# Second stage of a MetaFormer layer: per-token statistics by one instruction kind, and another order of transfers and copies

**Profiler page.** The page is one execution under the profiler, slowest core; times in us unless marked ns, Lnnn a source line. Parts: engine busy times, 40 slices in busy tenths (PEclk is TensorE's granted clock), DMA queues, the critical chain, the costliest instruction groups (busy, mean ns, idle before and its releaser), DMA issues. The chain is left out here.

```text
span 845.9 us, 14017 instructions
## 1 busy us (share of the span) xinstructions
PE 696.3 (82%) x4374; PEld 484.3 (57%) x4374; DVE 661.4 (78%) x1843; ACT 546.1 (65%) x1179; POOL 466.6 (55%) x324
## 2 busy tenths in 40 slices
PE   1898899999998278778898889887677878999995
PEld 0544444444444178767777777776455634777773
DVE  4788899989986200699999899898999865688884
ACT  0687888888887356667877777775455443555552
POOL 1287888887886400567777777777777730000000
PEclk9999999999999779999999999999888989999997
DMA  6178999999999987699999999996889879788843
GB/s 160 51 199 244 276 258 270 273 269 255 280 277 313 340 291 315 249 350 363 311 383 402 387 319 387 402 393 209 299 298 307 314 248 365 283 304 303 303 156 131
DMA packets 185883, 243.94 MB, mean 288 GB/s; under 512 B 6988, under 2 KB 138316, under 8 KB 178124
## 3 DMA queue, kind: packets, MB, share of 16 engines
q1 hardware_dynamic: 184908, 242.31, 84.8%
q10 hardware_dynamic: 896, 0.69, 0.3%
HBM read 142.32 MB, written 100.66 MB: 287 GB/s over the span
## 5 line engine op out<-in xcount | busy, mean ns | idle before, releaser
L665 PE MATMUL psum<-w_proj,rows_turned 64*128 64x320 f32 x1024 | 193.7, 478 | 27.4 <-DVE x_centred L543 9.5
L665 PEld LDWEIGHTS psum<-w_proj,rows_turned 64*128 64x128 f32 x1024 | 82.6, 187 | 118.9 <-DVE x_centred L543 33.3
L622 ACT ACTIVATE two_gates<-psum,small 128x192 f32<-128x192 f32 x352 | 125.2, 418 | 28.1 <-PE psum L665 25.4
L1112 PE MATMUL psum<-wide 128*128 128x128 f32 x832 | 100.9, 281 | 20.1 <-ACT wide L1200 20.1
L1112 PEld LDWEIGHTS psum<-wide 128*128 128x128 f32 x832 | 98.5, 198 | 20.9 <-issue 20.7
L963 ACT ACTIVATE squares<-psum 128x128 f32<-128x128 f32 x280 | 70.7, 277 | 61.1 <-PE psum L943 60.3
L1424 POOL TENSOR_TENSOR centred<-big,small 128x512 f32<-128x512 f32 x64 | 65.3, 1042 | 74.7 <-DVE small L1328 74.7
L943 PE MATMUL psum<-squares,v_t 128*128 128x128 f32 x560 | 100.3, 299 | 3.0 <-DVE squares L1015 1.0
L1151 PEld LDWEIGHTS psum<-w_out,turned 128*128 128x128 f32 x512 | 67.6, 211 | 50.9 <-ACT turned L1221 49.9
L1413 POOL TENSOR_TENSOR x_centred<-x,small 128x1024 f32<-128x1024 f32 x32 | 60.8, 1901 | 65.0 <-DVE small L1310 65.0
L1151 PE MATMUL psum<-w_out,turned 128*128 128x128 f32 x512 | 71.8, 299 | 26.4 <-ACT turned L1221 26.4
(11 more groups left out here) (151 smaller groups left out, 1430.8 us busy)
## 6 DMA issues: line engine op xcount, KB each, us to landing
x_in<-in_x SPq DMA_DIRECT2D x64, 512.0 KB, 6.1
pair<-ab_scratch SPq DMA_DIRECT2D x26, 1024.0 KB, 9.9
wide<-ab_scratch SPq DMA_DIRECT2D x22, 1024.0 KB, 11.9
x_in<-g_scratch SPq DMA_DIRECT2D x32, 512.0 KB, 7.4
x_scratch<-x SPq DMA_DIRECT2D x32, 512.0 KB, 7.6
wx_scratch<-wide SPq DMA_DIRECT2D x30, 512.0 KB, 10.8
g_scratch<-two_gates SPq DMA_DIRECT2D x22, 512.0 KB, 7.0
ab_scratch<-x SPq DMA_DIRECT2D x11, 1024.0 KB, 6.3
```

The lines of the kernel that those rows point to most:

```text
L622: last = act.activation(gates[u % 3][:, r, par * GATES:(par + 1) * GATES], psum[:, bank + par, par * 2 * C:par * 2 * C + GATES], ACT.Sigmo ...
L665: last = pe.matmul(psum[:, bank + par, 0:PROJ], rows_turned[rows, u % 2, r, :], w_proj[rows, weight_places[par]], start=True, stop=True)
L1112: last = pe.matmul(psum[:, q, c * P:(c + 1) * P], a_rows[:, q, 2 * c + par, :], b_ring[s][:, 4 * q + c, par], start=par == 0, stop=par == 1)
```

**Timings so far.**

- median of 3 runs: 850.29 us (846.86 to 851.53)
- the profiled execution: 847.67 us, span 845.9 us
- TensorE busy: 696.3 us (82%)
- VectorE busy: 661.4 us (78%)
- ScalarE busy: 546.1 us (65%)
- GpSimd busy: 466.6 us (55%)
- DMA, mean over the span: 288 GB/s
- mean granted TensorE clock: 0.953

**Task.**

```python
# first part, x -> x + conv(_ln_c(x))
z = layer_norm(pair_representation, ln_pair_g, ln_pair_b)
A = sigmoid(z @ gate1_w + gate1_b) * (z @ linear1_w + linear1_b)
B = sigmoid(z @ gate2_w + gate2_b) * (z @ linear2_w + linear2_b)
A = A * m; B = B * m
G = sigmoid(z @ gate_w + gate_b)
vals = einsum('bikc,bjkc->bijc', A, B)
out = G * (layer_norm(vals, ln_out_g, ln_out_b) @ out_w + out_b) * m
# second part, t -> t + ffn(_ln_t(t)), with t the 65,536 tokens of 64 channels
Wx = einsum('bti,hi->bth', x, W)
Wx = batch_norm(Wx)                 # mean and variance over all tokens
yt = sigmoid(wx_t + yt @ V.T)       # step by step along the tokens
...
```

**Patch.** VectorE gets mean and variance of a token out of one statistics instruction for every two tokens (16 in a step, over 128 values each; the tokens are interleaved so that the even and the odd values are two tokens), for the products and for the sum alike. The four reductions, the two scalings to a mean, and ScalarE's two squarings go, and the inverse root is taken in the same step as the statistics. GpSimd scales before it subtracts, and VectorE's list has another order. SyncE issues operand a of two groups ahead as soon as it is laid in rows, b, the gate and x each behind a wait of its own, and stores a projected block one step sooner. ScalarE lays the first half of the next operand in rows between its two copies of the products, instead of at the start of the next step.

```diff
@@ -737,8 +731,9 @@
         a_rows = wide[:, 4096:6144].rearrange("p (g f i) -> p g f i", g=2, f=CG)
         a_in_rows = sem("a_in_rows")
         vals = big[:].rearrange("p (s j c) -> p s j c", s=2, c=C)
-        v_sums, v_neg, x_sums, x_neg = (small[:, 2 * n:2 * n + 2, :] for n in range(4))
-        sums2_vx = small[:, 8:10, :]
+        stats_vx = small[:, 0:12, :].rearrange("p a b -> p (a b)")
+        stats = stats_vx.rearrange("p (s a r f) -> p s a r f", s=2, a=2, f=6)
+        moments = stats_vx.rearrange("p (s a g f) -> p s a g f", s=2, a=2, f=3)
         var_vx, once_vx, twice_vx = (psum[:, 7, n * 2 * GRP:(n + 1) * 2 * GRP] for n in range(3))
         copy_vx, y_vx = (small[:, n:n + 2, :].rearrange("p a b -> p (a b)") for n in (12, 16))
         root_vx = small[:, 18:22, :].rearrange("p (s a) g -> p s a g", s=2)
@@ -1031,20 +1026,24 @@
                     load_a(sp, n, first_ld[n % FIRST])
                     load_b(sp, n, first_ld[n % FIRST])
 
-                sp.wait_ge(quad_done, 2 * (NCG - FIRST) + 2)
-                load_a(sp, NCG, a_ld[a_slot(NCG)])
+                for n in (NCG, NCG + 1):
+
+                    sp.wait_ge(a_in_rows, 2 * (n - FIRST) + 2)
+                    load_a(sp, n, a_ld[a_slot(n)])
 
                 def body(it0, u0, products):
                     t = UM * it0 + u0
-                    if products and t + NCG + 1 < NB:
-                        n = t + NCG + 1
+                    n = t + NCG + 1
+                    if products and n < NB and not b_is_there(n):
 
                         sp.wait_ge(quad_done, 2 * (n - 2) + 2)
-                        if not a_is_there(n):
-                            load_a(sp, n, a_ld[a_slot(n)])
-                        if not b_is_there(n):
-                            load_b(sp, n, b_ld[b_slot(n)])
-                    it, u = lag(it0, u0, 7, UM)
+                        load_b(sp, n, b_ld[b_slot(n)])
+                    n = t + NCG + 2
+                    if products and n < NB and not a_is_there(n):
+
+                        sp.wait_ge(a_in_rows, 2 * (n - 2) + 2)
+                        load_a(sp, n, a_ld[a_slot(n)])
+                    it, u = lag(it0, u0, 6, UM)
                     if exists(it, u, UM, NB):
                         e = UM * it + u
                         sp.wait_ge(wx_kept, 2 * e + 2)
@@ -1054,12 +1053,15 @@
                     if exists(it, u, UM, NB):
                         e = UM * it + u
 
+                        after(sp, gated, e - 1)
+                        sp.sem_inc(taken, 1)
+                        sp.dma_start(x_in[:, 2 + u, :].rearrange("p (h f) -> p h f", h=2),
+                                     block_tokens(g_d, image_half(e), token_rows(e))).then_inc(x_ld2[u], 16)
+
                         after(sp, x2_ready, e - 1)
                         sp.sem_inc(taken, 1)
                         sp.dma_start(x_in[:, u, :].rearrange("p (h f) -> p h f", h=2),
                                      block_tokens(x[0], image_half(e), token_rows(e))).then_inc(x_ld2[u], 16)
-                        sp.dma_start(x_in[:, 2 + u, :].rearrange("p (h f) -> p h f", h=2),
-                                     block_tokens(g_d, image_half(e), token_rows(e))).then_inc(x_ld2[u], 16)
                     it, u = lag(it0, u0, 2, UM)
                     if exists(it, u, UM, NB):
                         e = UM * it + u
@@ -1208,10 +1210,9 @@
                         if n + 1 < NCG:
                             lay_in_rows(n + 1, q, (n + 1) % FIRST, first_ld[(n + 1) % FIRST], 32 * ((n + 1) // FIRST) + 32)
 
+                lay_in_rows(NCG, 0, a_slot(NCG), *a_loaded(NCG))
+
                 def body(it0, u0, more):
-                    if more:
-                        n = UM * it0 + u0 + NCG
-                        lay_in_rows(n, 0, a_slot(n), *a_loaded(n))
                     it, u = lag(it0, u0, 2, UM)
                     if exists(it, u, UM, NB):
                         e = UM * it + u
@@ -1242,32 +1243,22 @@
                         after(act, wx_done, 2 * e - 2)
                         act.activation(x2_turned[:, u, :], psum[:, 2:4, :].rearrange("p a b -> p (a b)"),
                                        ACT.Copy).then_inc(x_turned, 1)
-                    it, u = lag(it0, u0, 3, UM)
-                    if exists(it, u, UM, NB):
-                        e = UM * it + u
-                        act.wait_ge(x_centred, e + 1)
-
-                        after(act, x_sum2, e)
-                        act.activation(squares[:, 1, :], x2_centred[:, u, :], ACT.Square).then_inc(x_squares, 1)
-                    it, u = it0, u0
-                    if exists(it, u, UM, NB):
-                        e = UM * it + u
-                        act.wait_ge(v_centred, e + 1)
-                        after(act, v_sum2, e)
-                        act.activation(squares[:, 0, :], centred[:, u, :], ACT.Square).then_inc(v_squares, 1)
                     if more:
 
                         t = UM * it0 + u0
                         after(act, v_centred, (t // NCG) * NCG)
-                        for q in range(2):
-                            keep(t + NCG, q)
+                        keep(t + NCG, 0)
+                        n = t + NCG + 1
+                        if n < NB:
+                            lay_in_rows(n, 0, a_slot(n), *a_loaded(n))
+                        keep(t + NCG, 1)
                 over_steps(act, body)
                 act.activation(tiny[0:C, 1:2], tiny[0:C, 2:3], ACT.Sigmoid)
                 run_sigmoids(act, main_sig, warm)
 
             @block.vector
             def _(dve):
-                dve.memset(sums2_vx, 1.0).then_inc(roots, 1)
+                dve.memset(stats_vx, 1.0).then_inc(roots, 1)
                 dve.wait_ge(roots, 1)
 
                 def body(it0, u0, more):
@@ -1275,21 +1266,21 @@
                     def deviations(first, last):
 
 
-                        if isinstance(t, int) and not 1 <= t < NB + 4:
+                        if isinstance(t, int) and not t < NB + 3:
                             return
-                        base = CHM * (t - 1) + 1
+                        base = CHM * t + 1
                         if first == 0:
-                            after(dve, x_sum2, t - 3 if not isinstance(t, int) else min(t - 3, NB))
-                            after(dve, v_sum2, t if not isinstance(t, int) else min(t, NB))
-
-                            after(dve, v_normed, t - 2 if not isinstance(t, int) else min(t - 2, NB))
-                            after(dve, x_normed, t - 5)
-                            dve.tensor_scalar(var_vx, sums2_vx.rearrange("p a g -> p (a g)"), V_SCALE / C, EPS * V_SCALE,
-                                              ALU.mult, ALU.add).then_inc(roots, 1)
+                            after(dve, x_stats, ROWS * (t - 2 if not isinstance(t, int) else min(t - 2, NB)))
+                            after(dve, v_stats, ROWS * (t + 1 if not isinstance(t, int) else min(t + 1, NB)))
+
+                            after(dve, v_normed, t - 1 if not isinstance(t, int) else min(t - 1, NB))
+                            after(dve, x_normed, t - 4)
+                            dve.tensor_scalar(var_vx, moments[:, u0].rearrange("p a g f -> p (a g) f")[:, :, 2],
+                                              V_SCALE / C, EPS * V_SCALE, ALU.mult, ALU.add).then_inc(roots, 1)
                         rsqrt_in_psum(dve, roots, base + 1, var_vx, once_vx, twice_vx, copy_vx, y_vx,
                                       root_vx[:, u0].rearrange("p a g -> p (a g)"), max(first, 1), last)
 
-                    def sum_x2(h):
+                    def stats_x2(h):
 
                         it, u = lag(it0, u0, 3, UM)
                         if exists(it, u, UM, NB):
@@ -1298,18 +1289,11 @@
                                 dve.wait_ge(x2_ready, e + 1)
 
                                 after(dve, x_centred, e - 1)
-                            half = slice(h * ROWS, (h + 1) * ROWS)
-                            dve.tensor_reduce(x_sums[:, u, half], groups(x2[:, u, :])[:, half, :], AX_X,
-                                              ALU.add).then_inc(x_sum, 1)
-
-                    def mean_x2():
-
-                        it, u = lag(it0, u0, 3, UM)
-                        if exists(it, u, UM, NB):
-                            dve.wait_ge(x_sum, 2 * (UM * it + u) + 2)
-                            dve.tensor_scalar(x_neg[:, u, :], x_sums[:, u, :], -1.0 / C, None, ALU.mult).then_inc(x_mean, 1)
-
-                    def sum_vals(h):
+                            for r in range(4 * h, 4 * h + 4):
+                                dve.bn_stats(stats[:, u0, 1, r, :], x2[:, u, r * P:(r + 1) * P].rearrange(
+                                    "p (t c) -> p c t", t=2)).then_inc(x_stats, 1)
+
+                    def stats_vals(h):
                         it, u = it0, u0
                         if exists(it, u, UM, NB):
                             e = UM * it + u
```

(101 more changed lines are left out.)

**Predicted.** VectorE was taken to bound the second stage's steps; 10 us from the first 24 steps and 14 us from the last sum to 24 us, less 1 or 2 perhaps given back by the third stage: 827 us, range 813 to 843.

**After the run.** New time over old: 0.9412, so faster.

| | before | after |
|---|---|---|
| median | 848.58 us (4 runs, 843.3 to 851.53) | 798.88 us (4 runs, 795.67 to 800.34) |
| ratio, 95% interval | | 0.9412 (0.9368 to 0.9457) |
| span of the profiled execution | 845.9 us | 795.9 us |
| VectorE busy | 661.4 us | 612.7 us |
| ScalarE busy | 546.1 us | 487.1 us |

The kernel became 5.9% faster, 50 us, where 23 us were forecast, and the time lies under the range.

What follows compares the result with a forecast made beforehand.

Steps and rivals of the forecast that it cites:

- VectorE bounds the steps: Second stage: VectorE, busy 73.96 of 80 us and later 38.87 of 40, sets the step of about 10.4 us.
- 1.6 us less of VectorE's time in a step: Second stage, per step: reductions (5.1 us) and two small scalings (about 0.3) go, 16 statistics instructions add 3.8 us.
- The steps with products go only to about 10.0 us, 24 x 0.4 = 10 us: First 24 second-stage steps: TensorE's 9.2 us and DMA at 0.99, 368 GB/s, limit the saving to 10 us.
- The earlier store helps there: First 24 second-stage steps: storing sooner helps, as ScalarE waits 11.0 us in 160 for the store.
- The last steps go to 9.1 us, 13 x 1.1 = 14 us: Last 12 to 14 second-stage steps, without products: GpSimd comes next at about 8.0 us a step; 14 us saved.
- The third stage may give back 1 or 2 us: Third stage: its first loads have less time, which may cost 1 or 2 us of the 24 us sum.
- The strongest way to a slower kernel: Second stage: DMA already binds, new order delays later transfers, VectorE-GpSimd loop lengthens; 10.8 us steps, about 862 us; slower 0.07.

**Why the prediction was wrong.**

The main cause of the measured 50 us is that two limits of nearly the same height were taken away together. Before, a step of the second stage with products took 10.52 us, and two things held it near there. One was VectorE's own work, 10.05 us. The other was a loop through the queue of transfers, about 10.5 us: all six transfers of a step were issued in a burst after VectorE's last instruction, and the operands and the store landed 10 to 13 us later (medians from 400 to 560 us). With the new statistics alone the kernel took 839.6 us (these steps 10.46 us), with the new order of transfers and copies alone 832.4 us (10.06 us), and with both 798.9 us (9.49 us), beside 847 to 849 us before. With only SyncE's transfers put back into the changed kernel it took 845.8 us, no gain at all.

**"VectorE bounds the steps" was only half of it.** With the order alone VectorE was busy 79.18 of 80 us and the steps were 10.05 us, so its work did hold them from below. But the steps before took 10.52 us, and with the statistics alone they still took 10.46 us: the next limit did not stand behind VectorE, it stood beside it. VectorE's small idle times before the batch statistics (8.7 us in 160, waiting for ScalarE, which in turn waited 11.0 us for the store) were its trace.

**"1.6 us less of VectorE's time in a step" was right in size, by two errors that cancel.** A step in which VectorE never waits went from 10.05 us (with the order alone) to 8.52 us, so 1.5 us less. The 16 new instructions came to 3.3 us and not 3.8. But the six reductions had not held VectorE for the 5.1 us of their durations: each next instruction began 0.08 us before the record of the last one ended, and from start to start they came to 2 x 1.13 + 4 x 0.60 = 4.7 us. And the ten small instructions of the inverse root, which ran between the reductions at about 0.1 us each, now partly follow each other at 0.22 us.

**"The steps with products go only to about 10.0 us, 24 x 0.4 = 10 us" was the step that failed.** They went to 9.49 us in the mean. From block 2 to 22 that saved 20.5 us, another 4.5 us came from block 0 to 2 and 2.2 us before block 0: 27.2 us in place of 10. The 10.0 us rested on reading a DMA share of 0.99 at 368 GB/s as a ceiling, with TensorE's 9.2 us and some waiting in front of it. The same transfers then ran at 415 GB/s with a share of 1.03. The share counts the time in which packets are under way, and says little on how much more would go through: it was 0.97 at 361 GB/s and 1.01 at 405 GB/s over the steps with products. The page of the kernel before already had more, in its 22nd of 40 slices of 21 us, 402 GB/s:

```profile
GB/s 160 51 199 244 276 258 270 273 269 255 280 277 313 340 291 315 249 350 363 311 383 402 387 319 387 402 393 209 299 298 307 314 248 365 283 304 303 303 156 131
```

Where the ceiling is, a run of the changed kernel with one matmul of every pair of the products left out shows: TensorE's work fell from 118.4 to 96.0 us over 13 blocks and the rate stayed at 415 GB/s.

The Trainium skill, in "DMA: Bandwidth & Descriptors", section "Where 436 GB/s comes from", puts the ceiling of the 16 ports that lead into SBUF, onto which a core's 16 DMA engines are joined, at 435 GB/s; the trace agrees, as the 415 GB/s held over 120 us stay under it, at 95%. The same section says that the HBM side binds transfers to and from SBUF at about 358 GB/s; the trace does not agree, as this core, alone at work, held 415. By the Trainium skill's "Perfetto Trace Analysis", section "Roofline", a core that runs alone may go over its share of 358, up to about 120% of it, and with that the trace agrees (415 / 358 = 116%).

**"The earlier store helps there" was right but far too small.** It was counted inside those 10 us. With only the store put back one step the kernel took 823.2 us, 24 us more (between 16 and 30); with all transfers put back it took 845.8 us, 47 us more. These 47 us are no gain of the transfers by themselves: on the old statistics, transfers and laying together gave 14.4 us, since VectorE's 10.05 us stops them. The earlier laying in rows by ScalarE was not in the sum at all and is worth 9.7 us in the changed kernel (808.6 us without it): without it TensorE waits up to 0.8 us in each step for the copy of the turned block.

**"The last steps go to 9.1 us, 13 x 1.1 = 14 us" was too small as well.** The nine steps up to the last sum with x went from 10.11 to 8.24 us, which saved 16.8 us, and VectorE was busy 71.68 of 74.19 us there. GpSimd, priced at 8.0 us a step, did not hold them up: its work was 66.37 / 9 = 7.4 us. 9.15 us is what these steps took with the statistics alone: VectorE's work was the same (72.29 us), but ScalarE waited for the store, 25.5 us in the 82 us. So the 9.1 us forecast for the whole change is what only half of it gives; the sum had no term for the store here.

The 13 steps also hold the end of the second stage, after the last sum, where the last blocks are still normalised and projected. From the last sum to the aggregate of the statistics it took 25.1 us before and 19.0 us after, so the last steps saved 23.0 us in all in place of 14. With the statistics alone it was 25.1 us still: ScalarE waited 5.33 us there in one piece for a store that was issued one step later. With the order alone it was 20.3 us.

**"The third stage may give back 1 or 2 us" did not come.** It took 142.4 and 142.6 us.

**The strongest way to a slower kernel did not come either.** It feared that the new order of transfers holds back later ones. It was the old order that did so, with 99.9 us of 160 in one wait of the queue, and the loop between VectorE and GpSimd by way of the inverse root did not bind: VectorE waited for GpSimd 0.3 us in the last nine steps.

**What to carry to other kernels.**

When a step is bound by one engine, and the runner-up is a loop through transfers, price both together: relieve either alone and the other keeps most of it (7 and 14 us here, 50 us together). Look at when a queue issues its transfers; if all of a step's transfers leave in one burst behind one wait, the engines idle for their landing even where the DMA share reads 0.99; waits of their own, one transfer two groups ahead and a store one step sooner were worth 47 us here, once VectorE was relieved. A DMA share near 1 is not the ceiling: compare the rate with the highest that any stretch of the kernel holds (402 GB/s here, where the mean of the steps was 361).

**What the runs showed of the hardware.**

- The DMA engines moved 361 GB/s at a busy share of 0.97, 405 at 1.01 and 415 at 1.03, with the same transfers of 0.5 and 1 MB. They stayed at 415 GB/s when TensorE's work in the stretch fell by 19%.
- A statistics instruction over 128 values lasts 282 ns in its own record, and eight in a row filled 1.65 to 1.68 us, 0.21 us each; a reduction over 512 values takes 0.675 us. For 1,024 values, mean and variance together took eight statistics instructions, 1.66 us, where the sum alone took 1.35 us in two reductions.
- TensorE's granted clock over the last nine steps was 0.83 before and 1.00 after, and the same projection matmuls (128 x 512) took 747 ns in the mean there before and 596 ns after. So before, the clock was for part of that stretch at its lower level, 1.2 GHz, and after at 2.4 GHz throughout. Before, the engine had been idle for up to 5.2 us at a time in that stretch; after, its longest wait was 2.0 us. VectorE filled those steps both times, and what the clock alone is worth was not measured.
